# A cross-attention stage rewritten from pairs of token tiles to one token tile a pass, with context sums that come out transposed

## What was changed

The stage goes by one tile a pass, and the steps of the pass before and after it are put between those of its four batches. The two groups of heads of a batch are taken together. The pieces that have 64 rows or 64 columns (head pairs in the queries times key weights, the upper 64 of the 192 context numbers in scores and sums) are put on the two halves of the array. The context sums have the values as the stationary side and the probabilities as the moving one, so that they come out with the context numbers on partitions and are not transposed back. The last key is handled by subtracting its values from those of the other 256 keys (GpSimd, in place) and adding it back as a bias when the sums leave PSUM. Scores are negated, the mask is added by VectorE in the instruction that takes the minimum, from a mask that a DMA spreads over all partitions. The loop is unrolled over the 8 tiles. The last tile's projections move into the scan stage.

```diff
 TensorE
-                    mm(bank[4 + h % 4][:, 0:PW], c_wk[:, h, 0:P], q3[:, h // 2, :])
-                    mm(bank[4 + h % 4][0:DC2, PW:2 * PW], c_wk[:, h, P:DC], q3[:, h // 2, :]).then_inc(PE3.done(f"qk{h}"), 1)
...
-                        mm(bank[s % 2][:, 0:KEYS], qp3[:, 0, b, g * P:(g + 1) * P], cT1[j][:, b % BT, :], True, False)
-                        mm(bank[s % 2][:, 0:KEYS], qp3[0:DC2 + 2, 1, b, g * P:(g + 1) * P], cT2[j][0:DC2 + 2, b % BT, :], False, True)\
...
-                            last = mm(bank[4 + u % 2][:, 0:DC], pT3[u % 2][:, c, :], cN[b // BT][:, b % BT, c, 0:DC], c == 0, c == 1)
...
-                            last = nc.tensor.transpose(bank[6 + u % 2][:, c * P:(c + 1) * P], op3[u % 2][:, c * P:(c + 1) * P], ident)
+            def attn1_queries_keys(t, hi):
+                pe.wait_ge(*(AP3.after("lo_evac1", t) if hi else AP3.after("q_evac", t)))
+                for c in range(4):
+                    for e in range(2):
+                        w, q = c_wk[e * HD1:(e + 1) * HD1, c, :], q3[e * HD1:(e + 1) * HD1, c, :]
+                        if hi:
+                            last = mm(bank[6 + e][c // 2 * DC2:(c // 2 + 1) * DC2, c % 2 * P:(c % 2 + 1) * P], w[:, P:DC], q)
+                        else:
+                            last = mm(bank[6 + e][:, c * P:(c + 1) * P], w[:, 0:P], q)
+                last.then_inc(PP3.done("qk_hi" if hi else "qk_lo"), 1)
+            def attn1_scores(t, i):
...
+                    pe.wait_ge(*VM3.after(f"m{i - 1}_1", t))
+                for g in range(2):
+                    mm(bank[g][:, 0:KEYS], qlo3[j][:, i, g * P:(g + 1) * P], cT1[j][:, i, :], True, False)
+                for g in range(2):
+                    last = mm(bank[g][:, 0:KEYS], qhi3[j][g * DC2:(g + 1) * DC2, i, :], cT2[j][g * DC2:(g + 1) * DC2, i, :], False, True)
+                last.then_inc(PS3.done(f"sc{i}"), 1)
...
+            def attn1_sums(t, i):
+                j = t % 2
+                pe.wait_ge(*AR3.after(f"pT{i}", t))
+                pe.wait_ge(*GK3.after(f"sub{i}", t))
+                for st in (AV3, VV3):
+                    pe.wait_ge(*(st.after(f"oT{i - 1}", t) if i else st.after("oT3", t - 1)))
+                for c in range(2):
+                    mm(bank[4][:, 0:PW], cN[j][:, i, c, 0:P], pT3[i % 2][:, c, :], c == 0, c == 1)
+                for c in range(2):
+                    last = mm(bank[5][c * DC2:(c + 1) * DC2, 0:PW], cN[j][:, i, c, P:DC], pT3[i % 2][:, c, :])
+                last.then_inc(PV3.done(f"ov{i}"), 1)
...
+            def attn1_tensor(t):
+                nxt = t + 1 < NT
+                attn1_scores(t, 0)
+                if nxt:
+                    attn1_transpose(t + 1)
+                if t:
+                    attn1_probs_T(t - 1, 3)
+                    attn1_sums(t - 1, 2)
+                if nxt:
+                    attn1_queries(t + 1)
+                attn1_scores(t, 1)
+                if nxt:
+                    attn1_queries_keys(t + 1, False)
+                attn1_probs_T(t, 0)
+                if t:
+                    attn1_sums(t - 1, 3)
+                attn1_scores(t, 2)
+                if nxt:
+                    attn1_queries_keys(t + 1, True)
+                attn1_probs_T(t, 1)
+                attn1_sums(t, 0)
+                if t:
+                    attn1_values(t - 1)
+                attn1_scores(t, 3)
+                if t:
+                    attn1_out(t - 1)
+                attn1_probs_T(t, 2)
+                attn1_sums(t, 1)
+            pe.wait_ge(*XE.sem_value("x1"))
 VectorE
-                        nc.vector.reduce_max(nmx3[:, s % 4:s % 4 + 1], bank[s % 2][:, 0:KEYS], AX, negate=True)\
...
+                    nc.vector.tensor_tensor_reduce(pr3[u], bank[g][:, 0:KEYS], mk3[t % 2][:, i, :], 1.0, -MASKED, ALU.add, ALU.min,
+                                                   accum_out=nmx3[:, u:u + 1]).then_inc(VM3.done(f"m{i}_{g}"), 1)
...
+                nc.vector.tensor_scalar_add(oT3[t % 2][:, 1, :, i * S:(i + 1) * S],
+                                            view(bank[5][:, 0:PW], "p (h s) -> p h s", s=S),
+                                            clh3[t % 2][:, i:i + 1]).then_inc(VV3.done(f"oT{i}"), 1)
 GpSimd
+                for i in range(BT):
+                    nc.gpsimd.tensor_tensor(cN[j][:, i, :, 0:DC], cN[j][:, i, :, 0:DC],
+                                            cLb[j][:, i, :].unsqueeze(1).broadcast_to((P, 2, DC)), ALU.subtract).then_inc(GK3.done(f"sub{i}"), 1)
```

More of the change, by code:

```diff
@@ L71 @@
[L71 to L79, removed]
@@ new lines @@
+    "attn1_max_vector": """
+        m0_0 m0_1 m1_0 m1_1 m2_0 m2_1 m3_0 m3_1""",
+    "attn1_exp_scalar": """
+        e0_0 e0_1 e1_0 e1_1 e2_0 e2_1 e3_0 e3_1""",
+    "attn1_probs_vector": """
+        r0_0 n0_0 r0_1 n0_1 r1_0 n1_0 r1_1 n1_1 r2_0 n2_0 r2_1 n2_1 r3_0 n3_0 r3_1 n3_1""",
+    "attn1_probs_tensor": """
+        pt0 pt1 pt2 pt3""",
+    "attn1_probs_scalar": """
+        pT0 pT1 pT2 pT3""",
+    "attn1_keys_vector": """
+        last half""",
+    "attn1_values_gpsimd": """
+        sub0 sub1 sub2 sub3""",
@@ L82 @@
+    "attn1_sums_tensor": """
+        ov0 ov1 ov2 ov3""",
+    "attn1_sums_scalar": """
+        oT0 oT1 oT2 oT3""",
+    "attn1_sums_vector": """
+        oT0 oT1 oT2 oT3""",
+    "attn1_out_tensor": """
+        o wo""",
+    "attn1_out_scalar": """
+        o_evac""",
+    "attn1_out_vector": """
+        bias x""",
     "scan_norm_vector": """
@@ L421, in perceiver_kernel @@
         ints = steps("ffn_weights_float")
-        wk_zero = sem("attn1_zero_done")
-        NU = 2 * BT * 2
-        CTX3 = 16 * 5
+        keys_in = [sem(f"attn1_keys_in{j}") for j in range(2)]
+        values_in = [sem(f"attn1_values_in{j}") for j in range(2)]
+        KEYS3, VALUES3 = 16 * 4, 16 * 2
         passed = sem("waits_passed")
@@ L558, in _ @@
                     load_tokens(sp, r, it)
+            sp.wait_ge(mask_out, 16)
+            sp.wait_ge(*PE2.all(NR))
+            for t in range(2):
+                load_mask3(sp, t)
             sp.wait_ge(*RT.sem_value("etab"))
@@ L582, in _ @@
                 sp.dma_start(dst.bitcast(i32), I[src].rearrange("(k p) n -> p k n", p=P)).then_inc(weights5_in, 16)
[L584 to L589, removed]
+            for t in range(2, NT):
+                sp.wait_ge(*PS3.after("sc3", t - 2))
+                sp.wait_ge(*VM3.after("m3_1", t - 2))
+                load_keys3(sp, t)
+                load_mask3(sp, t)
+                sp.wait_ge(*PV3.after("ov3", t - 2))
+                sp.wait_ge(*GK3.after("sub3", t - 2))
+                load_values3(sp, t)
             with sp.Fori(0, NPAIR) as p:
@@ L644, in _, with attn1_rstd, attn1_less_last @@
             pool.sem_inc(GN3.sem, GN3.round())
-            with pool.Fori(0, NPAIR) as p:
-                layer_norm_gpsimd(pool, VN3, GN3, "ln", p)
+            pool.sem_inc(GK3.sem, GK3.round())
+            def attn1_rstd(t):
+                pool.wait_ge(*VN3.after("ln_var", t))
+                nc.gpsimd.tensor_tensor(LN[3][:, t % 2:t % 2 + 1], LN[2][:, t % 2:t % 2 + 1], K["mhalf"][:, 0:1], ALU.pow)\
+                    .then_inc(GN3.done("ln_rstd"), 1)
+            def attn1_less_last(t):
+                j = t % 2
+                pool.wait_ge(values_in[j], VALUES3 * (t // 2 + 1))
+                for i in range(BT):
+                    nc.gpsimd.tensor_tensor(cN[j][:, i, :, 0:DC], cN[j][:, i, :, 0:DC],
+                                            cLb[j][:, i, :].unsqueeze(1).broadcast_to((P, 2, DC)), ALU.subtract).then_inc(GK3.done(f"sub{i}"), 1)
+            attn1_rstd(0)
+            attn1_rstd(1)
+            for t in range(NT):
+                attn1_less_last(t)
+                if t + 2 < NT:
+                    attn1_rstd(t + 2)
             pool.wait_ge(weights5_in, 48)
@@ L817, in _ @@
                 act.wait_ge(*VEO.all(NOVF))
[L819 to L845, removed]
@@ L847, in _, with attn1_norm_T, attn1_queries @@
-            xnT_evac(PT3, AT3, xnT3, bank[0], "xnT", "tr", 0)
-            with act.Fori(0, NPAIR - 1) as p:
-                attn1_scalar(p, p + 1)
+            for st in (AP3, AE3, AR3, AV3, AO3):
+                act.sem_inc(st.sem, st.round())
+            def attn1_norm_T(t):
+                act.wait_ge(*PP3.after("tr", t))
+                nc.scalar.copy(view(xnT3, "p a b -> p (a b)"), bank[6][:, 0:D]).then_inc(AP3.done("xnT"), 1)
+            def attn1_queries(t):
+                act.wait_ge(*PP3.after("q", t))
+                nc.scalar.copy(view(q3, "p a b -> p (a b)"), bank[7]).then_inc(AP3.done("q_evac"), 1)
@@ new lines, in attn1_queries_keys, with attn1_exp @@
+            def attn1_queries_keys(t):
+                act.wait_ge(*PP3.after("qk_lo", t))
+                for e in range(2):
+                    nc.scalar.mul(view(qlo3[t % 2], "p b (c e s) -> p e c b s", e=2, s=S)[:, e],
```

(160 more changed lines are left out.)

321 lines of the change are left out of this document (134 added, 187 removed).

## What the kernel has to compute

```python
x = x + _L0_xattn_ref(...)
x = x + _L0_attn_ref(...)
x = x + _L0_ffn_ref(...)
x = x + _L1_xattn_ref(_layernorm(x, axis=-1), ctx_768, mask_BxS2_bk0, W_q, W_k, W_v, W_o, b_o)
x = x + _L1_attn_ref(...)      # a scan
x = x + _L1_ffn_ref(...)
...
def _L1_xattn_ref(x, context, mask, W_q, W_k, W_v, W_o, b_o):
    q = (x @ W_q).reshape(b, n, HEADS, DIM_HEAD)
    k = (context @ W_k).reshape(b, j, HEADS, DIM_HEAD)
    v = (context @ W_v).reshape(b, j, HEADS, DIM_HEAD)
    sim = jnp.einsum('bihd,bjhd->bhij', q, k) * DIM_HEAD ** (-0.5)
    sim = jnp.where(mask[:, None, None, :], sim, max_neg)
    attn = jax.nn.softmax(sim, axis=-1)
    out = jnp.einsum('bhij,bjhd->bihd', attn, v).reshape(b, n, INNER)
    return out @ W_o + b_o
```

## The kernel as it stood

| what | us |
|---|---|
| time, median of 3 runs (lowest to highest) | 702.89 (702.66 to 703.64) |
| the profiled execution: its time, its span | 706.87, 705.2 |
| busy in the span: PE, PEld, DVE, ACT, POOL | 625.9, 454.3, 336.6, 224.4, 55.1 |
| the stage's first transposes on TensorE, the scan's first transposes, in the chain of work that ended last | from 308.62, from 541.78 |
| share of that chain: PE, DVE, issue, ACT | 75%, 7%, 7%, 7% |

### One profiled run, no edit

One profiled execution on the slowest core, in us unless ns is written; L12 is line 12 of the kernel. 1 busy time (PEld: TensorE's weight loads), 2 busy tenths in 40 slices (PEclk: granted clock), 3 DMA queues, 4 the chain that ended last, 5 costly groups with the idle time before them and its releaser, 6 DMA issues.

```text
span 705.2 us, 11578 instructions
## 1 busy us (share of the span) xinstructions
PE 625.9 (89%) x3864; PEld 454.3 (64%) x3864; DVE 336.6 (48%) x912; ACT 224.4 (32%) x511; POOL 55.1 (8%) x72
## 2 busy tenths in 40 slices
PE   3587878789989999969999999999999978979998
PEld 2354545446488998845865865785686454568886
DVE  2347566553231211234843862782594779452221
ACT  1162716353211111013433433432332655431111
POOL 1001010100400100230000000020010100100000
PEclk9899989987999999979999999999999988989999
DMA  9936089960229887044250061034000000000000
GB/s 258 305 78 164 27 249 383 292 154 1 74 79 354 283 305 282 31 153 141 62 164 0 0 164 60 0 112 112 1 0 1 1 0 2 1 3 0 17 15 31
DMA packets 54016, 76.87 MB, mean 109 GB/s; under 512 B 5429, under 2 KB 42646, under 8 KB 53982
## 3 DMA queue, kind: packets, MB, share of 16 engines
q1 hardware_dynamic: 52446, 72.23, 33.1%
q0 software_dynamic: 1536, 4.20, 1.7%
HBM read 68.26 MB, written 8.16 MB: 108 GB/s over the span
## 4 chain that ended last, share of the span: by engine, by line
PE 75%; DVE 7%; issue 7%; ACT 7%; POOL 2%; DMA 1%; POOLq 0%; DVEq 0%; SPq 0%; ACTq 0%
PE ps L1514 68%; PE ps L1819 2%; PE ps L1527 2%; PE ps L1836 2%; POOL big L640 1%; ACT L759 1%; DVE big L450 1%; ACT big L744 1%; PE ps L1918 1%; ACT big L874 1%; DVE big L1302 1%; DVE big L1368 1%; PE ps L1714 1%; ACT L717 1%; DVE big L1324 1%
## 5 line engine op out<-in xcount | busy, mean ns | idle before, releaser
L1514 PE MATMUL ps<-big 128*128 128x256 f32 (+12 forms) x3400 | 578.3, 356 | 30.9 <-ACT big L705 3.7
L1514 PEld LDWEIGHTS ps<-big 128*128 128x128 f32 (+6 forms) x3400 | 398.9, 178 | 176.2 <-issue 95.8
L835 ACT ACTIVATE big<-ps,big 128x257 f32<-128x257 f32 x64 | 30.5, 477 | 73.6 <-DVE big L1307 43.7
L1527 PE MATMUL ps<-big 128*128 128x128 f32 x80 | 16.6, 352 | 30.8 <-DVE big L450 23.0
L1201 DVE TENSOR_TENSOR big<-big,ps 128x512 f32<-128x512 f32 x16 | 11.0, 689 | 67.4 <-ACT big L801 67.4
L459 POOL TENSOR_TENSOR big<-big 128x2 f32<-128x2 f32 x20 | 14.3, 718 | 321.1 <-DVE big L443 318.1
L1302 DVE TENSOR_REDUCE big<-ps 128x1 f32<-128x257 f32 x64 | 27.1, 424 | 20.7 <-PE ps L1514 20.7
L1527 PEld LDWEIGHTS ps<-big 128*128 128x128 f32 x80 | 11.4, 172 | 37.1 <-DVE big L450 19.1
L699 ACT COPY big<-ps 128x512 f32<-128x512 f32 x20 | 11.7, 586 | 67.7 <-PE ps L1527 67.6
L1282 DVE TENSOR_SCALAR big<-ps 64x256 f32<-64x256 f32 x32 | 13.3, 417 | 38.8 <-ACT big L828 38.8
L1316 DVE SCALAR_TENSOR_TENSOR big<-big,ps 128x192 f32<-128x192 f32 x64 | 26.5, 415 | 4.5 <-PE ps L1514 3.8
(11 more groups left out here) (169 smaller groups left out, 453.2 us busy)
## 6 DMA issues: line engine op xcount, KB each, us to landing
big<-in_e_gu SPq DMA_DIRECT2D x16, 1024.0 KB, 6.5
big<-in_ctx_N SPq DMA_DIRECT2D x16, 768.0 KB
big<-in_ctx_T SPq DMA_DIRECT2D x16, 514.0 KB
big<-in_e_dn SPq DMA_DIRECT2D x16, 512.0 KB, 7.8
big<-in_ctx_T SPq DMA_DIRECT2D x16, 257.0 KB
big<-in_ctx_last SPq DMA_DIRECT2D x8, 384.0 KB
expert_in<-big SPq DMA_DIRECT2D x1, 2944.0 KB, 19.4
big<-expert_in SPq DMA_DIRECT2D x16, 128.0 KB, 6.2
```

The lines of the kernel that those rows point to most:

```text
L835: nc.scalar.activation(pr3[s % 4], bank[s % 2][:, 0:KEYS], ACT.Exp, bias=nmx3[:, s % 4:s % 4 + 1], accum_out=sm3[:, s % 4:s % 4 + 1]).then ...
L1514: return nc.tensor.matmul(o, l, r, start=first, stop=last)
L1527: last = nc.tensor.transpose(bk[:, k * PW + j * P:k * PW + (j + 1) * P], rows[j][:, k * P:(k + 1) * P], ident)
```

## On the chip

The kernel now needs 4.9% less time.

The changed kernel takes 669.85 us (median of 4 runs, 663.53 to 672.67) against 703.26 us (4 runs, 702.66 to 706.13): a ratio of 0.9505, interval 0.9432 to 0.9578. The profiled execution has a span of 670.7 us, against 705.2 before.

The account below looks back on a forecast made before the run. The prediction took TensorE to bound the stage: 21.6 us a tile plus 1.2 of waits, eight tiles and 6 us, 188 against 233; with some 4 us from an earlier start, about 49 us go, giving 654 us, range 636 to 674.

Parts of the forecast that it names:

- TensorE sets the pace before and after: In the stage's pair of token tiles, TensorE was busy 55.08 of 57.50 us, VectorE 31.75 and ScalarE 20.82.
- the way to a slower kernel: One pair of score banks: each batch's steps run one after another, 7.5 us for 32 batches, about 770 us; slower 0.05.
- a batch falls from 3.92 to 3.4 us: One-tile batch on TensorE: transposes back removed, scores and context sums as full and half products, 3.4 us; a tile 13.4.
- every half pair at 0.59 us: Half-row and half-column products: 0.59 us a pair, from the old value projection's 8 pairs in 4.72 us.
- the queries times key weights fall from 4.9 to 2.4 us: Queries times key weights on TensorE lose their zero half, becoming 8 half pairs of 128 columns: 4.9 to 2.4 us a tile.
- the value projection stays at 2.4: Value projection on TensorE: claimed unchanged at 2.4 us a tile, as query and output projections at 1.7 each.
- The waits that the forecast saw in the queries times key weights before: Queries times key weights before, 9.7 us a pair beside sixteen 0.43 us products: their waits were to go.
- the sum was 21.6 us a tile: All TensorE work of one tile in the stage: 21.6 us, against 28.8 before.
- 1.2 us of waits a tile and 6 us at the two ends: Stage allowance: 1.2 us of waits a tile, making 22.8, plus 6 us of first preparation and last drain.
- 188 were forecast: Whole stage: 8 x 22.8 and 6 us, 188 us, against 233 before.
- the stage would start 4 us sooner: Start of the stage: after two tiles' expert sums instead of eight, some 4 us more saved.
- GpSimd's subtraction is free: Last-key subtraction on GpSimd: GpSimd is nearly idle, and the subtraction has most of a tile's time.

## Afterwards

### Why the prediction held, and which of its steps did not

Forecast were 654 us, range 636 to 674; measured were 669.85 against 703.26, inside the range and near its upper end.

The main cause of the shorter time is that TensorE, which sets the pace of the stage, needs 21.99 us for a tile, all of them busy, where it needed 57.50 us for two. Half of the 6.8 us that a tile became shorter is in the queries times key weights, 4.9 to 1.5 us. Their products on half of the array's rows run side by side: with these products on all 128 rows again a tile took 23.83 us and the kernel 684.82, 15.0 more. And their pieces of two shapes no longer alternate: even on all rows they took 3.3 us a tile and not the 4.9 of before (a comparison of the two kernels; the alternation was not tried by itself). A third, 2.2 us, is the waits, fill and drain that a pair had. That they are gone hangs on the order: with the next tile's transposes, queries and queries times key weights moved back to the end of a tile, and only the waits that go with them changed, a tile took 27.4 us and the kernel 710.11 us, no faster than before: 1.4 us a tile are left of the gain, and the later start of the stage (below) takes them back. The value projection gives 0.6 us. The transposed context sums, the heart of the rewrite to look at, save almost nothing: a batch takes 3.8 us instead of 3.92.

A half pair below is two products that use half of the array each and run side by side.

- *That TensorE sets the pace before and after, and that the way to a slower kernel (the steps of each batch one after the other, 770 us) was unlikely.* Right. VectorE, ScalarE and GpSimd have 11.0, 10.6 and 4.1 us of work in a tile of 22.0, and where more products made the tile 22.77 or 23.83 us long, TensorE was still busy all of it. The 28.8 us that the forecast set against its sum are half a pair's whole time; TensorE was busy in 27.5 of them.
- *That a batch falls from 3.92 to 3.4 us, with every half pair at 0.59 us beside full products at 0.43.* Wrong, 3.8. The half pairs do take 0.58 to 0.63, but the two full products behind them take 1.07 us instead of 0.87: the change back to the full shape was left out, twice a batch. With the halved score products made full, a tile grew by 0.44 us at the batch whose half products had a neighbour of their shape, by 0.24 where the neighbour had another half shape, and by 0.10 in all at the two batches between full products. The Trainium skill, "TensorEngine Tiling (Array Packing)", section "Tiling Modes", says that a change of tiling mode drains TensorE; the 0.2 us a change agree with it.
- *That the queries times key weights fall from 4.9 to 2.4 us and the value projection stays at 2.4.* Too little: 1.5 and 1.75. The price of 0.59 us was read from the value projection of the kernel before, where pieces on 128 and on 64 rows alternate every 0.58 us, so it held a change of shape for every half pair. In the kernel after eight products of 64 x 64 run in 0.62 us, and the value projection, all on 128 rows now, takes 1.75. The waits that the forecast saw in the queries times key weights before were not waits either: a head took 1.20 us for two products that take 0.87 without the changes. These errors and the one above nearly cancel, which is luck: the sum was 21.6 us a tile, measured are 22.0.
- *1.2 us of waits a tile and 6 us at the two ends.* The tiles in the middle have no waits. The ends cost 187.0 - 8 x 22.0 = 11 us, 5.0 at the first tile and its preparation and 6.2 at the last, where TensorE waited 3.04, 1.67, 1.10 and 1.50 us for VectorE. The stage came to 187.0 us, 188 were forecast: these two misses cancel as well.
- *That the stage would start 4 us sooner, after two tiles' expert sums instead of eight.* This is the step that failed, and it makes up 14 us of the 16 between 654 and 670. The kernel before already started its transposes after two tiles' sums (from 308.62 us; the other six sums ran from 309.02), so there was nothing to win; and in both kernels the first norm stands in GpSimd's program behind the gathers for all eight tiles, the last of which ended at 307.18 us before and at 313.69 after. The stage of the changed kernel started 10.1 us later. Of these, 3.1 are the last expert store, which landed in 5.43 us instead of 2.33 beside the two new 514 KB mask transfers, and 3.8 the first normalization, which took 4.20 us instead of 0.41 beside GpSimd's subtraction. With the mask transfers after the store and the subtraction after the normalizations, both are back (2.15 and 0.42 us) and the kernel takes 661.54 us; about 4 us of the 6.9 were lost again right behind, at a granted clock of 0.79 instead of 1.00, so part of that time is scatter between runs. The other 3 to 4 us are the time at which that store was issued, which differed by 5.7 us between runs of kernels that are the same up to there.
- *That GpSimd's subtraction is free because GpSimd is nearly idle.* Right for its time (3.6 us a tile), wrong at the start of the stage: it was priced by the room that GpSimd has and not by what VectorE does at the same moment.
- *The tail.* The part behind the stage, which now holds the last tile's projections, took 1.6 us longer; this was not in the sum. Kernels with the same program there differed by 3.7 us, so the 1.6 are not shown to be the projections.

### What to carry to other kernels

When an engine that runs its steps in order is the bottleneck, look first for the short chains in which it waits for copies of its own results, and put independent work between their links; without that the rewritten kernel was no faster than the one before. Count half-array products together with the change of shape on either side of them, and put pieces of the same shape next to each other. Work given to an idle engine or queue still meets others: check what runs at the moment at which it starts, above all at the seam to the stage before.

### What the runs showed of the hardware

- A side-by-side pair of 64-row products of 257 columns took 0.63 us where two full ones take 0.87, but two full products after a pair on half of the array took 1.07. Against full products the pair saved 0.44 us ahead of other products of its shape, 0.24 ahead of 64 x 64 ones, and 0.05 on the mean of two places between full products.
- Eight heads' products of 256 columns that alternate between 128 and 64 stationary columns took 1.20 us a head, where two products of one shape take 0.87.
- One VectorE instruction of 0.41 us took 4.20 us beside four GpSimd subtractions of 0.94 us each: with the subtractions after it, it took 0.42.
- A 128 KB store took 5.43 to 5.85 us to land beside two transfers of 514 KB that spread mask rows over all partitions, and 2.15 to 2.33 without.
- With pauses of 3.3 us a tile, the granted clock fell in the tile profiled from 374.98 to 403.18 (0.94 on the mean; eight records of scores at 0.50, the lower level of 1.2 GHz, 3.21 us against 1.74); TensorE had waited 0.47, 0.68, 1.19 and 0.94 us just before. The next tile had the same waits and stayed at 1.00.
